# State-space stage: batches in turn, decays in PSUM, convolution on TensorE, a quarter of the input products on GpSimd

## What was changed

- The rounds go batch by batch, 16 states each. While one batch runs, the coefficients and dt of the next are made between its rounds, and the sum of the one before is added to x.
- The convolution is three fp32 products with diagonal matrices on TensorE.
- B, C and the step projection come from one product with a widened weight; the B and C rows are picked by a 0/1 matrix straight from SBUF, without DRAM. GpSimd expands that matrix ahead of the rounds.
- The decay of a round is one 512-wide Exp that ScalarE writes to PSUM, and the scan reads it there.
- In every fourth round ScalarE copies the B row to SBUF and GpSimd makes the input product instead of VectorE.
- Rings of four rounds replace the buffers of eight.

```diff
-        da = view(0, 2, NB, SEQ)
-        db = view(4096, 2, NB, SEQ)
-        hst = view(8192, 2, NB, SEQ)
-        ch = view(12288, 2, NB, SEQ)
+        RING = 4
+        db, hst, ch, c_s = (view(2048 * i, RING, SEQ) for i in range(4))
...
-        def dve_conv_d(dve, c):
...
+        ROUNDS = NB * NSTATE
+        SHARE = 4
+        def sum_bank(t):
+            return 4 + t % 2
+        def on_pool(u):
+            return u % SHARE == 2
+        def by_pool(u):
+            return (u + SHARE - 3) // SHARE
...
+            def conv(t):
+                pe.wait_ge(S["ln_out"], n + t + 1)
+                pe.matmul(ps[:, t, :], diag_w[:, 1], ha[:, t, :], start=True, stop=False, skip_group_check=True)
+                pe.matmul(ps[:, t, 1:SEQ], diag_w[:, 0], ha[:, t, 0:SEQ - 1], start=False, stop=False,
+                          skip_group_check=True)
+                pe.matmul(ps[:, t, 0:SEQ - 1], diag_w[:, 2], ha[:, t, 1:SEQ], start=False, stop=True,
+                          skip_group_check=True).then_inc(S["conv_mm"], 1)
...
-                pe.matmul(ps[:, u % 2, :], ones16[:, :], bc_row[:, s, 0, t, :], start=True,
-                          stop=True).then_inc(S["bb_mm"], 1)
+                pe.matmul(ps[:, u % 2, :], row_pick[:, k, :], bc16[:, t, :], start=True, stop=True).then_inc(S["bb_mm"], 1)
...
+                if t + 1 < NB:
+                    if k == 5:
+                        rows(t + 1)
+                    elif k == 7:
+                        steps(t + 1)
+                    elif k == 12:
+                        direct(t + 1)
...
-                act.activation(da[:, s], dt_s[:, :, :], ACT.Exp, scale=rate).then_inc(S["da_ok"], 1)
+            def decay(u):
+                t, k = u // NSTATE, u % NSTATE
+                if k == 0:
+                    act.wait_ge(S["dt_ok"], t + 1)
+                if u >= 2:
+                    act.wait_ge(S["scan_ok"], u - 1)
+                act.activation(ps[:, 6 + u % 2, :], dt_s[:, t, :], ACT.Exp, scale=a_neg[:, k:k + 1]).then_inc(S["da_ok"], 1)
...
+            def b_copy(u):
+                act.wait_ge(S["bb_mm"], u + 1)
+                if by_pool(u) >= 2:
+                    act.wait_ge(S["pool_in"], by_pool(u) - 1)
+                act.activation(b_s[:, by_pool(u) % 2, :], ps[:, u % 2, :], ACT.Copy).then_inc(S["b_copied"], 1)
...
+            for u in range(ROUNDS):
+                t, k = u // NSTATE, u % NSTATE
                 c_copy(u)
+                if u + 2 < ROUNDS:
+                    if on_pool(u + 2):
+                        b_copy(u + 2)
+                    decay(u + 2)
+                if t + 1 < NB:
+                    if k == 6:
+                        biased(t + 1)
+                        high(t + 1)
+                    elif k == 8:
+                        soft_parts(t + 1)
+                    elif k == 9:
+                        middle(t + 1)
+                    elif k == 10:
+                        soft_log(t + 1)
...
             def states(u):
+                dve.wait_ge(S["da_ok"], u + 1)
+                if on_pool(u):
+                    dve.wait_ge(S["pool_in"], by_pool(u) + 1)
+                else:
+                    dve.wait_ge(S["b_free"], u + 1 - by_pool(u))
+                if u >= RING:
+                    dve.wait_ge(S["ch_ok"], u - RING + 1)
-                dve.tensor_tensor_scan(hst[:, s, t, :], da[:, s, t, :], db[:, s, t, :], 0.0, ALU.mult,
+                dve.tensor_tensor_scan(hst[:, u % RING, :], ps[:, 6 + u % 2, :], db[:, u % RING, :], 0.0, ALU.mult,
                                        ALU.add).then_inc(S["scan_ok"], 1)
...
+            for u in range(ROUNDS + 1):
+                t, k = u // NSTATE, u % NSTATE
+                if u < ROUNDS and not on_pool(u):
+                    inputs(u)
+                if u:
+                    states(u - 1)
+                if 0 < t < NB and k == 5:
+                    added_back(t - 1)
+                if t + 1 < NB:
+                    if k == 9:
+                        soft_one(t + 1)
+                    elif k == 11:
+                        low(t + 1)
+                        soft_sum(t + 1)
+                    elif k == 12:
+                        stepped(t + 1)
+            added_back(NB - 1)
...
+            for u in range(ROUNDS):
+                t, k = u // NSTATE, u % NSTATE
+                if u + 2 < ROUNDS and on_pool(u + 2):
+                    inputs(u + 2)
                 pool.wait_ge(S["cc_ok"], u + 1)
                 pool.wait_ge(S["scan_ok"], u + 1)
+                if u >= RING:
+                    pool.wait_ge(S["sum_mm"], u - RING + 1)
+                pool.tensor_tensor(ch[:, u % RING, :], hst[:, u % RING, :], c_s[:, u % RING, :],
+                                   ALU.mult).then_inc(S["ch_ok"], 1)
+                if t + 1 < NB and k == 7:
+                    rest(t + 1)
...
-        def sp_ssm(sp, c):
...
-                    for t in range(NB):
-                        dve.tensor_tensor(x[:, t, :], x[:, t, :], ps[:, 4 + t, :], ALU.add).then_inc(S["x_ok"], 1)
```

More of the change, by code:

```diff
@@ L166, in build @@
         dt_s, dtx = xc, sq
-        da = view(0, 2, NB, SEQ)
-        db = view(4096, 2, NB, SEQ)
-        hst = view(8192, 2, NB, SEQ)
-        ch = view(12288, 2, NB, SEQ)
[L171 to L180, removed]
+        RING = 4
+        db, hst, ch, c_s = (view(2048 * i, RING, SEQ) for i in range(4))
+        bc_s = view(8192, NB, SEQ)
+        bc16 = view16(10240, NB, SEQ)
+        bc_low = view(11264, NB, SEQ)
+        row_pick = view16(13312, 2 * NSTATE, P)
+        soft_a, soft_e, soft_l, soft_r = (view(15360 + 2048 * i, NB, SEQ) for i in range(4))
+        a_neg = view(23552, NSTATE)
+        b_s = view(24080, 2, SEQ)
+        diag_d = view(23568, P)
+        diag_w = view(23696, 3, P)
+        names = """consts_in params_in x_in0 x_in1 x_in2 x_in3 w_in0 w_in1 gates_out x_out lg_read lg_early lg_part x_tr x_cp
             consts16 ln_mean ln_xc ln_sq ln_var ln_log ln_rs ln_out logits lg_exp gate_ok
@@ L1842, in dve_attention @@
             added_back(NB - 1)
-        def dve_conv_d(dve, c):
-            w = pcol("conv_d")
-            for t in range(NB):
[L1848 to L1856, removed]
@@ L1858, in pe_ssm, with bank_read, mean, var @@
-        def pe_ssm(pe, c):
-            for t in range(NB):
+        ROUNDS = NB * NSTATE
[6 more added lines that the diff above has]
+            return (u + SHARE - 3) // SHARE
+        def bank_read(eng, u):
+            if on_pool(u):
+                eng.wait_ge(S["b_copied"], by_pool(u) + 1)
+            else:
+                eng.wait_ge(S["b_free"], u + 1 - by_pool(u))
+        def pe_ssm(pe, c, ready):
+            n = 4 * c["ln"]
+            def mean(t):
+                ready(pe, t)
+                pe.matmul(ps[:, t, :], mean_w, x[:, t, :], start=True, stop=True).then_inc(S["ln_mean"], 1)
+            def var(t):
+                pe.wait_ge(S["ln_sq"], n + t + 1)
+                pe.matmul(ps[:, 4 + t, :], mean_w, sq[:, t, :], start=True, stop=True).then_inc(S["ln_var"], 1)
+            def conv(t):
[5 more added lines that the diff above has]
+                          skip_group_check=True).then_inc(S["conv_mm"], 1)
+            def rows(t):
@@ L1860, in pe_ssm @@
                 pe.wait_ge(S["u_ok"], t + 1)
-                pe.matmul(ps[0:2 * NSTATE, t, :], pcol("w_bc"), hb[:, t, :], start=True, stop=True).then_inc(S["bc_mm"], 1)
-                pe.matmul(ps[0:DT_RANK, 4 + t, :], pcol("w_dt"), hb[:, t, :], start=True, stop=True).then_inc(S["t1_mm"], 1)
-            for t in range(NB):
+                if t >= 2:
+                    pe.wait_ge(S["x_ok"], 4 * c["x_upd"] + t - 1)
+                pe.matmul(ps[:, sum_bank(t), :], pcol("w_all"), hb[:, t, :], start=True, stop=True).then_inc(S["bc_mm"], 1)
@@ L1864, in pe_ssm, with steps @@
+            def steps(t):
                 pe.wait_ge(S["bc_ok"], t + 1)
[L1865 to L1873, removed]
+                dt = slice(2 * NSTATE, 2 * NSTATE + DT_RANK)
+                pe.matmul(ps[:, sum_bank(t), :], pcol("w_dtp")[dt], bc_s[dt, t, :], start=True,
+                          stop=True).then_inc(S["z_mm"], 1)
@@ new lines, in direct @@
+            def direct(t):
+                pe.wait_ge(S["z_act"], t + 1)
+                pe.matmul(ps[:, sum_bank(t), :], diag_d, ha[:, t, :], start=True, stop=False, skip_group_check=True)
+            mean(0)
+            mean(1)
+            mean(2)
+            var(0)
+            mean(3)
+            var(1)
+            var(2)
+            pe.wait_ge(S["diag_ok"], 4)
+            conv(0)
+            var(3)
+            for t in range(1, NB):
+                conv(t)
+            rows(0)
@@ L1893, in sums @@
                 pe.wait_ge(S["ch_ok"], u + 1)
-                pe.matmul(ps[:, 4 + t, :], ident, ch[:, s, t, :], start=False, stop=False,
+                pe.matmul(ps[:, sum_bank(t), :], ident, ch[:, u % RING, :], start=False, stop=(k == NSTATE - 1),
```

(150 more changed lines are left out.)

99 lines of the change are left out of this document (48 added, 51 removed).

## The computation

```python
x = x + _L1_attn_ref(_layernorm(x), ...)        # stage "D" of "ABACDC"

# inside _L1_attn_ref, x is the normalised input
u = silu(xp[:, :-2] * conv_w[0] + xp[:, 1:-1] * conv_w[1] + xp[:, 2:] * conv_w[2])
Bcoeff, Ccoeff = split(u @ W_bc + b_bc, 2)      # 16 states each
A = -exp(A_log)                                 # 128 features x 16 states
dt = softplus((u @ W_dt + b_dt) @ W_dtp + b_dtp)
# for each batch, feature d and state n, along the 512 positions l:
#   h[l] = exp(A[d, n] * dt[l, d]) * h[l-1] + Bcoeff[l, n] * dt[l, d] * x[l, d]
#   y[l, d] += Ccoeff[l, n] * h[l]
return y + x * Dcoeff
```

## Where the time went without the edit

| what | us |
| --- | --- |
| median of 3 timed runs (2044.2 to 2047.36) | 2045.94 |
| span of the profiled execution | 2042.8 |
| busy in the span: TensorE / VectorE / ScalarE / GpSimd | 1750.9 / 1535.0 / 1335.6 / 659.5 |
| x of the stage before is ready, first product of this stage starts | 1400.12 |
| first scan starts | 1452.81 |
| first addition to x after the last round starts | 1592.30 |

### Profiler output for the unedited kernel

How to read it: one execution, slowest core, us unless ns; L and a number is a source line. 1 busy time by engine, 2 the same in 40 slices (tenths; PEclk the granted TensorE clock), 3 DMA queues, 4 the chain that set the end, 5 groups by cost and what they waited for, 6 DMA issues and landing times.

```text
span 2042.8 us, 24703 instructions
## 1 busy us (share of the span) xinstructions
PE 1750.9 (86%) x8787; PEld 1104.1 (54%) x8806; DVE 1535.0 (75%) x2489; ACT 1335.6 (65%) x2125; POOL 659.5 (32%) x735
## 2 busy tenths in 40 slices
PE   7999799889898889998678888997577677888998
PEld 5888466656666547886333334783122223333786
DVE  6888687777778757887777754885899777773786
ACT  6999577676866778997366666555644436666554
POOL 1444211011111112445244421322599525433131
PEclk9999899999999988999889898998799879998999
DMA  3221000000000002221000000200000000000110
GB/s 98 78 69 64 19 19 1 19 19 19 19 0 19 11 11 74 68 73 47 1 1 1 1 1 1 89 26 0 10 3 34 0 1 1 1 1 1 62 53 21
DMA packets 23770, 52.89 MB, mean 26 GB/s; under 512 B 2336, under 2 KB 6816, under 8 KB 23648
## 3 DMA queue, kind: packets, MB, share of 16 engines
q1 hardware_dynamic: 23648, 51.30, 7.9%
HBM read 49.66 MB, written 1.64 MB: 25 GB/s over the span
## 4 chain that ended last, share of the span: by engine, by line
PE 57%; DVE 21%; ACT 16%; issue 4%; POOL 1%; DMA 1%; SPq 0%; POOLq 0%; DVEq 0%; ACTq 0%
PE ps L557 9%; PE ps L559 9%; PE ps L558 9%; DVE arena L2003 5%; DVE arena L1719 4%; PE ps L1338 3%; PE ps L1369 3%; PE ps L786 3%; PE ps L789 3%; PE ps L787 3%; ACT arena L1510 2%; ACT arena L1459 2%; PE ps L1327 2%; DVE arena L1994 1%; PE ps L1357 1%
## 5 line engine op out<-in xcount | busy, mean ns | idle before, releaser
L668 DVE TENSOR_TENSOR hid_lo<-arena,hid_hi 128x512 fp32r<-128x512 f32 x384 | 340.2, 899 | 67.6 <-ACT arena L617 65.5
L1719 DVE TENSOR_REDUCE arena<-ps 128x1 f32<-128x512 f32 (+3 forms) x352 | 215.8, 640 | 59.2 <-PE ps L1342 53.6
L1510 ACT ACTIVATE arena<-ps 128x1024 f32<-128x1024 f32 (+3 forms) x256 | 167.9, 703 | 107.3 <-PE ps L1357 106.7
L557 PE MATMUL ps<-x_hi,w_hi 128*128 128x512 f32 x512 | 209.1, 408 | 2.7 <-DVE arena L760 2.7
L558 PE MATMUL ps<-x_lo,w_hi 128*128 128x512 f32 x512 | 203.7, 398 | 0.0
L559 PE MATMUL ps<-x_hi,w_lo 128*128 128x512 f32 x512 | 203.4, 397 | 0.0
L614 ACT ACTIVATE hid_hi<-ps,wslot 128x512 fp32r<-128x512 f32 x256 | 177.1, 692 | 34.1 <-PE ps L559 6.3
L1625 POOL TENSOR_SCALAR_AFFINE_SELECT arena<-arena 128x256 f32<-128x256 f32 x256 | 109.9, 435 | 229.5 <-ACT arena L1510 226.6
L1338 PE MATMUL ps<-arena 128*128 128x128 bf16 (+3 forms) x498 | 130.4, 325 | 55.1 <-DVE arena L1719 24.5
L617 ACT ACTIVATE arena<-ps,wslot 128x512 f32<-128x512 f32 x256 | 175.1, 684 | 0.0
L638 POOL TENSOR_TENSOR x<-x,arena 128x512 f32<-128x512 f32 x64 | 108.3, 1696 | 146.1 <-DVE arena L629 146.1
(11 more groups left out here) (316 smaller groups left out, 4252.2 us busy)
## 6 DMA issues: line engine op xcount, KB each, us to landing
arena<-gates_dram SPq DMA_DIRECT2D x96, 256.0 KB, 3.6
wslot<-pack_a SPq DMA_DIRECT2D x16, 514.5 KB, 3.7
wslot<-pack_b SPq DMA_DIRECT2D x8, 900.5 KB, 4.6
wslot<-pack_c SPq DMA_DIRECT2D x8, 768.0 KB, 4.2
res<-x_in SPq DMA_DIRECT2D x4, 256.0 KB, 4.8
out_dram<-res SPq DMA_DIRECT2D x4, 256.0 KB, 2.9
con<-consts_dram SPq DMA_DIRECT2D x1, 559.0 KB, 3.8
bc_dram<-arena SPq DMA_DIRECT2D x1, 384.0 KB, 3.2
```

What stands on the lines that cost most here:

```text
L557: pe.matmul(ps[:, bank, :], w1, hi, start=start, stop=False)
L668: dve.tensor_tensor(hid_lo[item % 2][:, k, :], hid32[:, k, :], hid_hi[item % 2][:, k, :].bitcast(F32), ALU.subtract).then_inc(S["hid_ok"], 1)
L1510: act.activation(pt[:, u % NPT, :, 0:n], ps[:, 2 * r:2 * r + 2, 0:n], ACT.Exp, scale=SCALE).then_inc(S["exp_ok"], 1)
L1719: dve.tensor_reduce(neg_max[:, i, heads[0]:heads[-1] + 1:step], ps[:, bank, 0:len(heads) * keys].rearrange("p (m k) -> p m k", k=keys), AX ...
```

## Expected

The prediction took VectorE's work, 121 us for 137, to set the rounds, with GpSimd and ScalarE not binding. Rounds -16, waits +2, front -23 and end -2 gave -39 us, so 2007 us, range 1990 to 2030.

## Measured

New time over old: 0.9959, so close to no change.

| | before | after |
| --- | --- | --- |
| median of 12 runs each, us | 2045.76 (2038.82 to 2057.17) | 2040.47 (2035.07 to 2049.37) |
| ratio of the times, 95% interval | | 0.9959 [0.9940, 0.9978] |
| span of the profiled execution, us | 2042.8 | 2040.9 |

The kernel is 0.2 to 0.6% faster: some 5 to 12 us by the interval, not the 39 us of the prediction. The medians alone would give 0.9974, inside the same interval. The small net gain is what is left of a gain of some 20 us at front and end after a loss of 13.5 us in the rounds. Three stretches of the changed kernel, by windows of its trace (length, then busy time and instructions of PE, PEld, DVE, ACT and POOL, granted TensorE clock, share and GB/s of DMA): from x being made ready to the first input product, the rounds to the end of the last scan, and from there to the next stage's first subtraction.

A forecast was written before the change was run, and what follows sets the result against it.

The forecast's parts named there:

- That the scan and GpSimd's product hold each other up, and that a decay in PSUM ends this: Rounds: with the decay read from PSUM, the scan falls from 1640 ns to about 1.22 us, GpSimd's product from 2165 ns to about 1.2 us.
- The work in the rounds: Rounds: VectorE needs 121 us for 137, GpSimd 100 us, ScalarE 103 us.
- The strongest way to a slower kernel: Rounds: GpSimd's products stay at 2165 ns, 173 us for 80, time ends at 2057 us; slower by over 0.2%: chance 0.09.
- Neither should bind, although a wait now and then will; I add 2 us: Rounds: GpSimd at 100 us and ScalarE at 103 us do not limit the time; occasional waits add 2 us.
- The share for GpSimd: Rounds: VectorE keeps 48 input products at about 0.6 us, 29 us; GpSimd has 80 products at 1.2 us.
- The front: Before the rounds: one batch's coefficients, no DRAM trip and taps on TensorE leave about 29 of 52 us, -23 us.
- The end: After the rounds: three of four additions to x are gone, about 2 us less.

## Afterwards

### Why the prediction was wrong

The prediction was 2007 us, 39 us under the kernel before; measured were 2040.47 us, with a ratio of 0.9959 [0.9940, 0.9978]. The direction was right, the size was not: 5 to 12 us by the interval. The main cause is that VectorE stood idle for 32.4 us of the 150.7 us of the rounds, behind steps of other engines that stood in the wrong place of their streams. (A round is one pair of batch and state; a batch has 16.)

**That the scan and GpSimd's product hold each other up, and that a decay in PSUM ends this: right.** Before, the scan took 1640 ns and the product 2165 ns; after, 1213 and 1296 ns, forecast were 1220 and 1200. With the decays put back to SBUF alone, the scan took 1654 ns, the product 1720 ns, and the stretch from the first input product to the next stage was 191.4 us in place of 155.0. The Trainium skill, page "SBUF — State Buffer", section "Who interferes with whom", states that a VectorE instruction with at most one SBUF input (outside its two-port modes) does not contend with GpSimd, and one with two SBUF inputs does with a GpSimd instruction that reads SBUF. The traces agree, by the numbers just given.

**The work in the rounds: right.** VectorE was reckoned at 121 us and was busy for 118.3; GpSimd at 100 us and was busy for 102.2; ScalarE at 103 us and was busy for 96.7. The strongest way to a slower kernel, that GpSimd's products stay at 2165 ns, did not come. TensorE, through which the waits ran, had no term in the forecast; it was busy for 107.2 us.

**"Neither should bind, although a wait now and then will; I add 2 us": this step failed.** In place of 2 us, VectorE was idle for 32.4 us of the 150.7 us of the rounds, where it had been idle for nothing in the 137.2 us before. That is the main cause of the missing gain: the rounds were forecast 14 us shorter and became 13.5 us longer, although VectorE works 18.9 us less in them. The prediction added up the work of three engines and asked which sum was largest. It did not follow the order in each engine's stream. Before, the decays and the states had room for eight rounds, and the streams held nothing but the rounds. Now a decay is made only two rounds ahead, since it needs a PSUM bank that a scan has left, the streams of four engines hold steps of the next batch, and each engine takes its steps in order, so that one step that waits holds up the row or the decay behind it. What the shorter lead of the decays costs by itself was not run. Two kinds of waits were shown:

- A step for the next batch (a side step) ahead of a row. VectorE's input product needs a B row, the coefficients of its state that TensorE broadcasts to all partitions. TensorE's step product (the product that makes the next batch's step sizes) stood ahead of the next B row and waited for a ScalarE step that itself stood behind a decay waiting for a scan: VectorE idle for 2.87 us, once in each batch that prepares another. It idled 1.65 us where TensorE's coefficient product waited for an addition to x that stood late in VectorE's own stream, and 2.46 us where VectorE had to wait for three ScalarE steps in a row, which stood behind a decay. The second and third batches took 40.7 us each, the last, without side steps, 30.4 us. With the same work spaced out, one side step per round, VectorE's idle time fell from 32.4 to 16.9 us and the stretch by 9.6 us. With the side steps left out, so that the result was no longer the stage's, the stretch fell by 27.5 us, about half of it idle time.
- A sum ahead of a row. TensorE's addition of an earlier round's product in PSUM waited for GpSimd's product and kept the next B row back. With this sum one round later, and nothing else changed, TensorE's waits for that product in the rounds fell from 11.1 to 0.2 us and the last batch fell from 30.41 to 27.06 us.

Both together, with all the work kept, took 17.7 us off the stretch and gave a ratio to the kernel before of 0.9864 [0.9832, 0.9895]. The granted TensorE clock in the rounds was 0.93 with and without the two moves, so the clock did not make this difference. VectorE's idle time was then 8.8 us of 133.0; 7.9 us of it were still waits for the B row, whose cause was not taken apart. The forecast's 39 us are not reached even so: the rounds are 4.2 us shorter than before the change, not 14, since VectorE is busy for 124.3 us where 121 were reckoned, and idle for 8.8 where 2 were.

**The share for GpSimd: reckoned at its full size, worth nothing.** The sum counted 48 input products on VectorE in place of 64, so 16 x 0.6 us, about 10 us less. With all 64 put back on VectorE, the stretch took 155.1 us against 155.0: 6.2 us more work, 5.4 us fewer waits. Work taken off an engine that already waits for others came back as waiting. Whether the share would pay once the order is mended was not tried.

**The front: right in kind, mis-sized.** Forecast were 29 us, measured 33.6 (52.25 before), 18.6 us saved instead of 23. Part of the rest can be seen in the trace: VectorE begins with four small products that build diagonal matrices, while GpSimd expands the row-picking matrix, and the layer norm waits for them. Three of the four take 4.02 us together beside GpSimd's copy of 3.60 us; the fourth, once that copy has ended, takes 0.28 us (timelines of VectorE and GpSimd in the changed kernel, and the line of the three by itself, with its shortest, median and longest duration in ns):

```profile
1403.32 4.02 DVE L2050 TENSOR_SCALAR arena<-con,par 128x128 f32<-128x128 f32 x3
1407.26 0.28 DVE L2051 TENSOR_SCALAR arena<-con,par 128x128 f32<-128x128 f32 x1
1407.45 1.87 DVE L2055 TENSOR_TENSOR xc<-x,ps 128x512 f32<-128x512 f32 x3
```

```profile
1403.46 3.60 POOL L2144 COPY arena<-col_pick 128x4096 bf16<-128x4096 bf16 x1 [2.59 <-DVE x L2318]
```

```profile
L2050 DVE TENSOR_SCALAR arena<-con,par x3: 275/278/3627, 1403.3 to 1407.1; 128x128 f32<-128x128 f32 x3
```

So two of the three took 0.28 us and one took 3.63 us, the length of the copy. At 0.28 us each the three would have taken 0.8 us. That the order of the two would give 3 us back is an estimate from these rows and was not run; the rest of the 4.6 us stays open.

**The end: right.** Forecast 2 us less, measured 1.6 (5.88 to 4.33 us).

The sum as it came: -18.6 (front) + 13.5 (rounds) - 1.6 (end) = -6.7 us in the stage, against -39 us forecast.

### What to carry to other kernels

When work moves into a loop that several engines share, adding up each engine's busy time gives only a lower bound: for each step that is added, write down what it waits for and what stands behind it in the same stream, and put it where its inputs are a round old. Moving work off an engine pays only while that engine is the full one; look at its idle time after each part of a change. An operand placed in PSUM can be worth more than the instruction's own time shows, if it keeps VectorE and GpSimd out of each other's way.

### What the runs showed of the hardware

- Of a two-operand VectorE instruction, the place of one operand decided what it cost beside GpSimd: the scan took 1213 ns with one operand in PSUM and 1654 ns with both in SBUF, and the GpSimd products 1296 and 1720 ns.
- The same subtraction and addition of 128x512 fp32 from SBUF took 692 ns in one place of the stream and 1640 ns in another, where a GpSimd product was under way; in the case shown it lasted until 0.54 us after the end of that product. Moving a step can change its length, not only its start.
- A 128x128 VectorE product with a scalar, a form that reads only one tensor, took 0.28 us alone, and one of three that met GpSimd's 3.60 us copy took 3.63 us. The same section of the Trainium skill's page "SBUF — State Buffer" counts this kind of instruction, in its two-port modes, among those that take the path shared with GpSimd, and says that the later one then waits for the whole of the other; the trace agrees, as one product took 3.63 us and the next starts at 1407.1 us, where the copy ends, though it does not name the mode.
